# A transformer stack on one core: two parts buffers, a second DMA queue in the prologue, tau scores over two banks in the drain

## The edit

The parts buffer gets an axis for the half of the tokens, so each half has its own; ScalarE then waits only for the stores of the batch before. In the first batch ScalarE's queue issues the K stores of both halves and the first K load, SyncE the Q ones; loads of x(1) and of later weights move behind the first operand loads. Side projections begin 8 slots later, and so does `prepare`. From tau tile 500 on, tau scores alternate between `ps_tau` and `ps_sig`; from slot 517 on, the weighted sums run two tiles closer.

```diff
+DRAIN, CLOSER = TILES - TAU_LAG + 1, TILES + 5
-PREPARE_AT = 24
+PROJECT_AT, PREPARE_AT = 8, 32
+def tau_bank(g):
+    if g < DRAIN:
+        return 0, g
+    return (g - DRAIN) % 2, max(DRAIN, g - 1)
...
-        parts = sb("parts", [P, 2, PARTS, HALF], BF16)
+        parts = sb("parts", [P, 2, 2, PARTS, HALF], BF16)
...
             def store_parts(b, g):
                 sp.wait_ge(low_ready, 4 * b + 2 * g + 2)
-                for s, scratch in enumerate((q_parts, k_parts)):
...
+                for s in range(1 if b == 0 else 2):
+                    store(sp, b, g, s)
...
-                        yield b * BATCH_SLOTS + 13 + 6 * g
+                        yield b * BATCH_SLOTS + PROJECT_AT + 13 + 6 * g
...
             load_x(0)
-            load_x(1)
-            load_later()
             for g in range(2):
                 store_parts(0, g)
             sp.wait_ge(stored, 16 * 4 * PARTS)
             for n in range(SLOTS):
-                load_operands(n)
+                load_operands(n, keys=n > 0)
+            load_x(1)
+            load_later()
...
# TensorE
-                wait(pe, tau_done, g)
+                which, free = tau_bank(g)
+                wait(pe, tau_done, free)
+                if g == DRAIN + 1:
+                    pe.wait_ge(run_ready, 2 * TILES)
                 for half in range(2):
-                    mm = pe.matmul(ps_tau[:, half, :], ...
+                    mm = pe.matmul((ps_tau, ps_sig)[which][:, half, :], ...
...
-                if 0 <= g - PV_LAG < TILES + TB:
-                    weigh(g - PV_LAG)
+                while weighed <= min(g - PV_LAG + 2 * (g >= CLOSER), TILES + TB - 1):
+                    weigh(weighed)
+                    weighed += 1
...
# ScalarE
-                    wait(act, stored, 16 * 2 * PARTS * (2 * b + g))
-                    act.activation(parts[:, s, 0, :], ...
+                    wait(act, stored, 16 * 4 * PARTS * b)
+                    act.activation(parts[:, g, s, 0, :], ...
...
             for _ in project(0, 0):
                 pass
+            for g in range(2):
+                act.wait_ge(low_ready, 2 * g + 2)
+                store(act, 0, g, 1)
+            act.wait_ge(stored, 16 * 4 * PARTS)
+            load_keys(act, 0)
...
# all four compute engines
-                    yield from project(b + 1, b * BATCH_SLOTS)
+                    yield from project(b + 1, b * BATCH_SLOTS + PROJECT_AT)
```

More of the change, by code:

```diff
@@ L250, in attend_heads, with store, load_keys @@
         block = ctx.enter_context(nc.Block())
+        def store(eng, b, g, s):
+            for i in range(PARTS):
+                eng.dma_start((q_parts, k_parts)[s][b * H:(b + 1) * H, i, :, g * HALF:(g + 1) * HALF], parts[:, g, s, i, :])\
+                    .then_inc(stored, 16)
+        def load_keys(eng, n):
+            eng.dma_start(kop[0:TERMS, n % SLOTS, :],
+                          k_parts[n:n + 1].rearrange("o j d t -> (o j d) t").unsqueeze(0)
+                          .to_broadcast([PARTS, PARTS * DH, N])).then_inc(ops_loaded[n % SLOTS], 16)
         @block.sync
@@ L266, in rows_of, with load_operands @@
                 return a[name].partition_broadcast(P)
-            def load_operands(n):
+            def load_operands(n, keys=True):
                 slot, done = n % SLOTS, ops_loaded[n % SLOTS]
@@ L272, in load_operands @@
                                  q_parts[n:n + 1, i].to_broadcast([PARTS, DH, N])).then_inc(done, 16)
-                sp.dma_start(kop[0:TERMS, slot, :],
-                             k_parts[n:n + 1].rearrange("o j d t -> (o j d) t").unsqueeze(0)
-                             .to_broadcast([PARTS, PARTS * DH, N])).then_inc(done, 16)
+                if keys:
+                    load_keys(sp, n)
             def store_parts(b, g):
                 sp.wait_ge(low_ready, 4 * b + 2 * g + 2)
-                for s, scratch in enumerate((q_parts, k_parts)):
-                    for i in range(PARTS):
-                        sp.dma_start(scratch[b * H:(b + 1) * H, i, :, g * HALF:(g + 1) * HALF], parts[:, s, i, :])\
-                            .then_inc(stored, 16)
+                for s in range(1 if b == 0 else 2):
+                    store(sp, b, g, s)
             def load_later():
@@ L421, in tau_scores @@
                     pe.wait_ge(mrow_loaded, 32 * head + 32)
-                wait(pe, tau_done, g)
+                which, free = tau_bank(g)
+                wait(pe, tau_done, free)
+                if g == DRAIN + 1:
+                    pe.wait_ge(run_ready, 2 * TILES)
                 for half in range(2):
-                    mm = pe.matmul(ps_tau[:, half, :], kop[:, head % SLOTS, of * P:(of + 1) * P],
+                    mm = pe.matmul((ps_tau, ps_sig)[which][:, half, :], kop[:, head % SLOTS, of * P:(of + 1) * P],
                                    qop[:, head % SLOTS, half * HALF:(half + 1) * HALF], start=True, stop=True)
@@ L478, in _ @@
             pe.wait_ge(pads_set, 3)
+            weighed = 0
             for g in range(SLOTS_ALL):
@@ L549, in project @@
                     done(dve.scalar_tensor_tensor(out=rest[:, s, :], in0=bank(n)[:, :], scalar=(bq, bk)[s][:, 0:1],
-                                                  in1=parts[:, s, 0, :], op0=ALU.add, op1=ALU.subtract), n)
+                                                  in1=parts[:, g, s, 0, :], op0=ALU.add, op1=ALU.subtract), n)
                 for g in range(2):
@@ L726, in high @@
                     arrived(n)
-                    wait(act, stored, 16 * 2 * PARTS * (2 * b + g))
-                    act.activation(parts[:, s, 0, :], bank(n)[:, :], ACT.Identity, bias=(bq, bk)[s][:, 0:1]).then_inc(hi_ready, 1)
+                    wait(act, stored, 16 * 4 * PARTS * b)
+                    act.activation(parts[:, g, s, 0, :], bank(n)[:, :], ACT.Identity, bias=(bq, bk)[s][:, 0:1]).then_inc(hi_ready, 1)
                 def middle(i):
@@ L732, in middle @@
                     read(u(f"{'qk'[s]}{g}"))
-                    act.activation(parts[:, s, 1, :], rest[:, s, :], ACT.Copy).then_inc(mid_ready, 1)
+                    act.activation(parts[:, g, s, 1, :], rest[:, s, :], ACT.Copy).then_inc(mid_ready, 1)
                 for i, at in ((0, 9), (1, 10)):
@@ L791, in tau_weights @@
                 wait(act, pv_done, g - TAU_RING + TB + 1 if g >= TAU_RING else 0)
-                act.activation(tau[:, g % TAU_RING, :], ps_tau[:, :, :].rearrange("p h q -> p (h q)"),
+                act.activation(tau[:, g % TAU_RING, :], (ps_tau, ps_sig)[tau_bank(g)[0]][:, :, :].rearrange("p h q -> p (h q)"),
                                ACT.Exp, scale=float(DH) ** -0.5).then_inc(tau_done, 1)
@@ L836, in project @@
                     pool.wait_ge(mid_ready, 4 * b + i + 1)
-                    pool.tensor_tensor(parts[:, s, 2, :], rest[:, s, :], parts[:, s, 1, :], ALU.subtract).then_inc(low_ready, 1)
+                    pool.tensor_tensor(parts[:, g, s, 2, :], rest[:, s, :], parts[:, g, s, 1, :], ALU.subtract).then_inc(low_ready, 1)
                 for g in range(2):
```

## The computation

```python
x = L0_attn_x                                   # (4, 1024, 128)
x = x + L0_attn(layernorm(x))                   # 16 heads of 8; the stage the change touches
x = x + L0_ffn(layernorm(x)); x = x + L1_attn(layernorm(x)); x = x + L1_ffn(layernorm(x))

def L0_attn(x):
    Q, K, V = proj(Wq, bq), proj(Wk, bk), proj(Wv, bv)
    S = einsum('bhnd,bhmd->bhnm', Q, K) / dh ** 0.5
    W_tau = softmax(S)
    W_sigma = 1 / ((1 + abs(S) / beta) ** 2 + t ** 2);  W_sigma /= W_sigma.sum(-1)
    f = 0.5 * (W_tau @ V) + 0.5 * (W_sigma @ V)
    y = f @ Wo.T + bo
    return x + ln_w * normalise(y) + ln_b
```

## The kernel as it stood

| | |
|---|---|
| median of 3 runs | 2033.2 us (2027.46 to 2033.25) |
| profiled execution | 2030.23 us, span 2028.4 us |
| busy in the span | DVE 1732.6 (85%), ACT 1598.6 (79%), PE 1588.8 (78%), POOL 1500.3 (74%) |
| first sigma-score matmul | at 44.68 us |
| last sigma scores, last tau scores | at 1556.49 and 1586.95 us |
| last copy of the sums | at 1591.99 us |

### Profiler output for the unedited kernel

How to read it: one execution, slowest core, us unless ns; L and a number is a source line. 1 busy time by engine, 2 the same in 40 slices (tenths; PEclk the granted TensorE clock), 3 DMA queues, 4 the chain that set the end, 5 groups by cost and what they waited for, 6 DMA issues and landing times. The chain is left out here.

```text
span 2028.4 us, 26725 instructions
## 1 busy us (share of the span) xinstructions
PE 1588.8 (78%) x8579; PEld 560.5 (28%) x8579; DVE 1732.6 (85%) x3742; ACT 1598.6 (79%) x1374; POOL 1500.3 (74%) x1026
## 2 busy tenths in 40 slices
PE   2678888887788888768888888888887587899966
PEld 1122222222222222222222222222221243366655
DVE  3789999997999999879999999999997388755556
ACT  2689999998999999979999999999999311222243
POOL 2989999997999999889999999999998001000000
PEclk7789999998999999989999999999999787877778
DMA  4100000000000000010000000000000000000001
GB/s 112 29 28 13 13 13 18 13 13 27 29 13 13 13 17 15 12 39 14 18 13 12 13 18 13 13 13 19 13 13 7 1 1 0 0 1 1 1 0 42
DMA packets 32491, 33.12 MB, mean 16 GB/s; under 512 B 5657, under 2 KB 23136, under 8 KB 32352
## 3 DMA queue, kind: packets, MB, share of 16 engines
q1 hardware_dynamic: 31056, 31.06, 5.0%
q10 hardware_dynamic: 1296, 0.35, 0.1%
HBM read 22.74 MB, written 8.39 MB: 15 GB/s over the span
## 5 line engine op out<-in xcount | busy, mean ns | idle before, releaser
L879 POOL TENSOR_TENSOR sigma_weights<-grown 128x1024 f32<-128x1024 f32 x480 | 909.7, 1899 | 0.0
L792 ACT ACTIVATE tau_weights<-ps_tau 128x1024 f32<-128x1024 f32 x512 | 720.8, 1408 | 37.4 <-PE ps_tau L424 37.3
L573 DVE TENSOR_SCALAR sigma_weights<-ps_sig 128x512 int32<-128x512 int32 x1024 | 690.6, 674 | 62.8 <-PE ps_sig L415 62.3
L778 ACT ACTIVATE sigma_weights<-sigma_weights,kernel_shape 128x2048 f32<-128x2048 f32 x256 | 611.1, 2387 | 0.2 <-POOL sigma_weights L879 0.2
L582 DVE TENSOR_TENSOR running_max<-ps_sig,running_max 128x512 f32<-128x512 f32 x896 | 604.3, 674 | 0.0
L852 POOL TENSOR_SCALAR grown<-sigma_weights,kernel_shape 128x1024 f32<-128x1024 f32 x480 | 540.1, 1125 | 78.9 <-DVE sigma_weights L573 78.4
L787 ACT ACTIVATE sigma_weights<-sigma_weights 128x2048 f32<-128x2048 f32 x256 | 588.9, 2301 | 0.0
L466 PE MATMUL ps_acc<-sigma_weights,v_heads 128*9 128x512 f32 x2048 | 533.0, 599 | 0.0
L466 PE MATMUL ps_acc<-tau_weights,v_heads 128*9 128x512 f32 x2048 | 531.5, 598 | 0.6 <-DVE sums L599 0.5
L424 PE MATMUL ps_tau<-q_operand,k_operand 128*128 128x512 bf16 x1024 | 311.2, 386 | 207.7 <-ACT tau_weights L792 200.2
L415 PE MATMUL ps_sig<-q_operand,k_operand 96*128 96x512 bf16 x1024 | 402.0, 393 | 73.1 <-DVE running_max L582 43.8
(11 more groups left out here) (169 smaller groups left out, 1440.5 us busy)
## 6 DMA issues: line engine op xcount, KB each, us to landing
q_operand<-q_parts SPq DMA_DIRECT2D x192, 48.0 KB
k_operand<-k_parts SPq DMA_DIRECT2D x64, 144.0 KB
q_parts<-parts SPq DMA_DIRECT2D x24, 128.0 KB, 2.3
k_parts<-parts SPq DMA_DIRECT2D x24, 128.0 KB, 2.3
x_res<-in_L_attn_x SPq DMA_DIRECT2D x8, 256.0 KB, 5.4
q_operand<-max_rows SPq DMA_DIRECT2D x128, 2.0 KB
out<-x_res SPq DMA_DIRECT2D x4, 512.0 KB, 3.2
experts<-in_L_ffn_expert_w SPq DMA_DIRECT2D x1, 512.0 KB
```

The source lines that it names most:

```text
L573: dve.tensor_scalar(sig[:, g % SIG_RING, cols].bitcast(I32), ps_sig[:, half, :].bitcast(I32), SIGN_OFF, None, ALU.bitwise_and).then_inc(ma ...
L778: act.activation(chunk(c), chunk(c), ACT.Ln, bias=shape[:, CHUNK * c // TB % H, 1:2]).then_inc(ln_done, 1)
L792: act.activation(tau[:, g % TAU_RING, :], ps_tau[:, :, :].rearrange("p h q -> p (h q)"), ACT.Exp, scale=float(DH) ** -0.5).then_inc(tau_do ...
L879: pool.tensor_tensor(sig[:, g % SIG_RING, :], t, t, ALU.mult).then_inc(sq_ready, 1)
```

## On the chip

The kernel now needs 1.4% less time.

| | before | after |
|---|---|---|
| median | 2031.94 us (5 runs, 2027.46 to 2033.25) | 2003.21 us (5 runs, 2001.39 to 2004.09) |
| ratio, 95% interval | | 0.9861 (0.9845 to 0.9877) |
| profiled span | 2028.4 us | 2001.9 us |

A forecast was written before the change was run, and what follows sets the result against it. The prediction took three stretches to be bound by waits, not by an engine's work: 9.5 (prologue) + 14.2 (side projections) + 3.3 (drain) - 2 (later slot) = 25 us, from about 2032 to 2007 us, range 1996 to 2018.

The forecast's parts named there:

- Side projections: Three later batches in the pipeline: the buffer wait that stops ScalarE goes, all 14.2 us of it counted as gain.
- TensorE's wait for K operands: At the three later batches: 13.9 us in three waits, expected mostly to stay.
- Prologue: Before the first scores, at 44.68 us: separate buffers and two queues take 9.5 us off.
- ScalarE's wait for the first half's stores: In the prologue: 7.11 us standing goes with a buffer per half; second half's stores move up by nearly 7 us.
- The second queue: In the prologue: saves about 1.9 us issuing three K stores, and up to 0.69 us for the K load.
- Drain: Final tau tiles and tail: a second score bank and closer weighted sums together save 3.3 us.
- the closer sums: In the drain's 4.46 us tail: two of the five tiles of sums, 0.89 us each, are taken out.
- the bank: In the drain: a second bank hides part of ScalarE's 0.70 us wait per tau tile over seven tiles, until PE binds.
- Later slot: In the pipeline's filling: first side work moves out of it, where ScalarE had room; a cost of 2 us.
- The way to the slower side: Filling and three batch boundaries: all 27 us given back and 8 more, 2041 us; slower by over 0.3% had chance 0.03.

## Looking back

### Why the prediction came out

The forecast was 2007 us in a range of 1996 to 2018; 2003.21 us was measured. The main cause is the second parts buffer, which gives each half of the tokens its own: made alone, it took the kernel from 2031.15 to 2010.67 us, ratio 0.9897, 20.5 us of the 28.7 that the whole change brings. The wait that it removes had stopped ScalarE once in the prologue and three times in the pipeline.

- **Side projections (the batches projected within the pipeline), forecast 14.2 us less, measured 15.8.** The forecast was that a stall of ScalarE in a pipeline whose engines are all nearly full is lost to all of them. With the buffers alone the three stretches of 64 tiles that project a batch became 6.4, 3.8 and 5.6 us shorter, where ScalarE's waits had been 6.1, 3.9 and 4.2 us. The mechanism was right and the size nearly so; batch by batch the match is no closer than the traces, which differ by up to 3 us in the first stretch. The forecast that TensorE's wait for K operands would mostly stay held with the buffers alone, 12.5 us of 13.9, and less well in the kernel after, 8.9.
- **Prologue, forecast 9.5 us, measured 8.3.** ScalarE's wait for the first half's stores, 7.1 us, was counted whole, and this term was too large. With the two parts buffers and everything on one queue it was worth 5.75 us (first scores at 38.93 us instead of 44.68, first store at the same time): once ScalarE no longer waited, the second half's stores stood behind the first half's on SyncE's queue, twelve stores back to back. The second queue, forecast at 1.9 us for three K stores and up to 0.69 for the K load, gave 2.56 us. The Trainium skill, page "DMA: Bandwidth & Descriptors", section "Issuing engines are not separate DMA queues", says that a second issuing engine saves only the sequencer's time for issuing; the trace agrees within half a microsecond, 2.5 to 3.0 us against 2.57 us of issue time.
- **Drain, forecast 3.3 us, measured 2.3.** The step that failed is the one that took two of the five tiles of weighted sums behind the last tau scores, 0.89 us each, out of the end. With the sums at their old distance and tau scores still alternating over two banks, the drain took the same 33.9 us; with one bank as well it took 36.2 us. So beside the second bank the closer sums gave nothing, and the bank gave all of the 2.3 us, more than the 1.5 us that the forecast left it. TensorE has the same tiles to weigh, and pulling them forward made it wait 2.17 us for the last sigma weights and put off the tau scores behind them. On the bank, the Trainium skill, page "Perfetto Trace Analysis", section "Matmuls", says that independent matmul groups should rotate through PSUM banks so that one is evacuated while the next computes; the trace agrees, with 0.48 us of idle time for most tau tiles instead of 0.70.
- **Later slot (side projections begin 8 slots later), charged 2 us.** The charge was not due. Added to the buffers, the slot brought the median from 2010.67 to 2007.09 us, a gain that is likely and not shown, since the intervals of the two ratios overlap (0.988 to 0.9915 and 0.9862 to 0.9893); alone it changed nothing (ratio 0.9999, 0.9988 to 1.001). In single traces the first batch pays, 3.3 us with the buffers and 3.7 without, and the second and third get 2.1 and 2.4 us shorter with them. The forecast's reason for the cost, that the side work had run while the pipeline filled, fits the first batch but was not tested, and 3 us is also the spread of that stretch. Why later projections profit was not tested either.
- **Sum.** The terms give 25 us, the two traces 26.4: +1.6 in the side projections, which hold the slot's own effect too, +2 from the charge for the slot that wasn't due, -1.2 in the prologue, -1.0 in the drain. So part of the closeness is luck: errors of 3.6 us one way met errors of 2.2 us the other way. The difference of the medians is 2.3 us larger than that of the traces, as the profiled executions lie 1.7 us under and 0.6 us over their medians. The way to the slower side was a longer K operand wait and lost filling slack, 8 us more than before on balance. (From 2032 us that makes 2040, not the 2041 that was written.) Of the two only the second can have shown, with the 3.3 us of the first batch; the K operand wait got shorter.

### What to carry to other kernels

Where several engines run nearly full in one pipeline, look for a short side job that waits on a transfer, even one that is 0.2% of the time per occurrence: a second buffer there was worth about what ScalarE had waited. When a wait goes, look at what stands in line behind it on the same queue before counting the wait whole. And in a drain, count the bound engine's remaining work: here, moving it about moved waits and saved nothing, while a buffer that let two engines overlap saved 2.3 us.

### What the runs showed of the hardware

A store of one part, 128 KB, took SyncE's queue 0.63 us to issue (three in 1.88 us), one after the other, so a chain of twelve was limited by issuing. Behind the last of them the loads began 1.7 us later with one queue and 2.3 us later with two.

The same code in the same stretch differed by 2.7 us, beside a different granted clock of TensorE. From tile 0 to 64 the kernel after took 197.5 us, and the kernel after with its drain undone, equal up to tile 500, took 194.8. Busy time per stretch (PE, PEld, DVE, ACT, POOL), granted clock, DMA share and GB/s, of the kernel after and then of the one with the drain undone:

```profile
37.00:60.00 23.00, 12.40 (x27) 3.38 (x26) 23.00 (x41) 8.53 (x5) 19.65 (x14) 0.50 0.46 129
60.00:80.00 20.00, 15.04 (x44) 2.51 (x44) 19.06 (x43) 14.08 (x17) 18.56 (x14) 0.77 0.10 28
80.00:100.00 20.00, 14.99 (x60) 4.78 (x62) 13.51 (x23) 16.46 (x15) 15.80 (x11) 0.91 0.00 1
```

```profile
37.00:60.00 23.00, 12.41 (x27) 3.39 (x26) 22.99 (x41) 8.53 (x5) 19.63 (x14) 0.50 0.46 131
60.00:80.00 20.00, 13.85 (x44) 2.50 (x44) 19.02 (x43) 14.26 (x17) 18.56 (x14) 0.85 0.09 26
80.00:100.00 20.00, 14.89 (x71) 4.93 (x72) 14.17 (x25) 17.14 (x16) 15.75 (x11) 1.00 0.00 1
```

Both stand at 0.50, the lower level of 1.2 GHz, while TensorE is half busy after the nearly idle wait for operands; the second rises to 2.4 GHz for more of the next stretch, and keeps it throughout 80 to 100 us. VectorE's wait for scores at the side projection was 2.66 us in the one and 1.33 us in the other. The clock does not settle it alone, though. The kernel after with one queue had 0.77 and then 1.00 in the same two stretches, counted from its tile 0, and took 197.8 us; the one with the sums at their old distance had 0.74 and 0.86 and took 197.0. So what the clock costs here stays open. A difference of up to 3 us in this stretch between single profiles is not read as an effect of an edit; the later projections agree within 0.2 us between the kernel after and the one with the drain undone (197.9 and 197.8, 198.2 and 198.0).
